# Moving one stage's late loads and the order of all steps in a fused three-stage attention kernel

## The chip, the cores and the metric

The kernel runs on the 8 NeuronCores of one Trainium2 chip. Each core works on one batch element and no core talks to another. Each core has a matrix engine (TensorE, PE in the profile; its weight loads are the row PEld), three engines for element-wise work (VectorE, DVE; ScalarE, ACT; GpSimd, POOL) and SyncE (SP), which here only issues DMA transfers. The metric is the device time of one execution in microseconds (us), read on the slowest core.

## The reference

For each of 8 batch elements, x (256 x 128) and a context (512 x 128) go through two layers. In the kernel these are three stages.

- **Stage A**, self attention: 16 heads of width 8 over x, a causal band of 64 keys with a slope per head, softmax, output projection, residual, layer norm.
- **Stage B**, cross attention from that result to the context (512 keys), residual, layer norm, then a feed-forward block (128 to 512 to 128, exact GELU), residual, layer norm.
- **Stage C**, the second layer: RMS norm of query and context, cross attention over the same 512 keys with a key mask, output projection, residual, RMS norm.

Everything is float32. In stages B and C the scores are made from operands that are split into bfloat16 parts, so that a product of parts carries float32 accuracy.

## The kernel before, in words

The 256 queries are two tiles (tile 0 and tile 1) of 128. Scores are made transposed, keys on the partitions, so that the exponentials can be weights for the values at once; the maximum over the keys is therefore found first, in a separate product with queries on the partitions (steps X), which DVE reduces. The maxima are transposed and added to the query operand (steps M), then come the scores (S, ACT takes the exponential) and the weighted values (P). R copies the raw sums out, D divides, W transposes, O projects and ends in a norm (N). K, Q, V are the projections, QS spreads the query parts over rows, CT and XT are transposes, BO and H make bias vectors, CN the norm of the context, T, U, F, G, Y the feed-forward block and the norms around it. WF and LW fold gains into weights on POOL; VZ fills the value tiles of a stage.

The order is written out by hand in ORDER (lines 63 to 77). A token such as `XB0.3@30` is step X of stage B, tile 0, index 3, with PSUM banks 3 and 0. `+2` puts two extra matmuls on zeros ahead of the step (`keep_warm`, line 372), which do nothing but keep PE busy. A small letter (`xB`) lets the other variant of the evacuation do the step: a lower-case x is one DVE reduction over both banks, an upper-case X is two; a lower-case m is emptied by ACT, an upper-case M by DVE. The class Plan turns this order into the numbers on which every engine waits. Each engine runs through the same list and does its part of each step, strictly in that order, so moving a step moves it on PE, ACT, DVE and POOL alike.

SP has its own short program (lines 301 to 346). It issues five early loads, waits for the first maxima of stage A, then issues four loads in a row: the constant rows of kstB, the last weights, the selector `sel` (768 KB) and the vectors `rows` (640 KB, every vector broadcast to 128 partitions). Then `stack_k` (line 309) writes the key parts of stage B to DRAM as they come and reads them back in another layout into kstB, which step X of stage B needs. After stage A's last P comes the feed-forward weight, and then the same for stage C. What POOL reads of `rows` waits on `rows_loaded`, as DVE's BO and last layer norm do.

The steps that the change and the prediction touch are in `own_maxima` (line 400), `own_scores` (431), `weighted_values` (474), `fill` (497) and the SP program.

Of the kernel before, what the change touches and what calls it, by code (L numbers as in the profile page):

```python
# [7 lines left out]
ALU = mybir.AluOpType  # L8
# [54 lines left out]
ORDER = """  # L63
KA@6+7 QA@2 VA@3 XA0.1@01 XA0.0@45 VZC CTB@6 XA1.1@23 KB@1 MA0@6 XA1.0@45 SA0.0@23 LWC SA0.1@56 WFB MA1@2 PA0.0 HB@0
CN PA0.1 PA0.2 PA0.3 BO@1 RA0 DA0@6+2 SA1.0@23 WA0@4 SA1.1@01 OA0@5 PA1.0 NA0 PA1.1 CTC@4 PA1.2 PA1.3 RA1 XTB0@2 DA1@4
QB0@3 WA1@1 OA1@5+4 NA1 QSB0.0@3 KC@2 xB0.1@56+1 XB0.0@01+1 XTB1@4 QB1@2+3 QSB0.1@6 XB0.2@45 VB@0 QSB1.1@2+1 XB0.3@30
mB0.0@1 QSB1.0@6 xB0.5@34 SB0.1@01+2 xB0.4@56 mB0.1@2 XB0.7@34 SB0.0@01+1 XB0.6@56+1 SB0.3@23 mB0.2@4 xB1.0@01+2
SB0.2@23 xB1.1@56 PB0.0 SB0.5@01 SB0.4@23 MB0.3@4 PB0.1 XB1.3@56 SB0.7@01 XB1.2@23 SB0.6@45 PB0.2 xB1.4@01 mB1.0@6 WFF
PB0.3 xB1.5@23 RB0 SB1.1@45 MB1.1@0 HF@1 DB0@6 SB1.0@23 XB1.7@01 WB0@4 SB1.2@56 SB1.3@23 MB1.2@4 OB0@0 SB1.5@56
SB1.4@01 NB0 xB1.6@23+1 PB1.0 TB0@6 UB0@4+2 MB1.3@6 SB1.6@23+3 FB0@6 GB0 SB1.7@01 PB1.1 PB1.2 PB1.3 YB0 RB1 XTC0@0  # L70
DB1@2 QC0@5 WB1@2 OB1@6+1 QSC0.0@1 QSC0.1@3 NB1 xC0.0@01 TB1@4 xC0.1@23+1 UB1@6+1 XC0.2@01 XC0.3@52 mC0.0@4+2 FB1@6
GB1 SC0.0@45+2 SC0.1@01+1 YB1 VC@6 xC0.5@45+2 xC0.4@23+2 XTC1@1 QC1@0+3 mC0.1@5 PC0.0 xC0.7@23 xC0.6@01 SC0.2@45
QSC1.0@6+1 SC0.3@23 MC0.2@5 QSC1.1@4 xC1.1@01 SC0.5@56 xC1.0@23+1 mC0.3@4 SC0.4@01 XC1.2@56 PC0.1 XC1.5@01 mC1.0@2+1
SC0.7@56 xC1.3@34 PC0.2 XC1.4@12 SC0.6@56 SC1.0@34+1 SC1.1@01 MC1.1@2 XC1.6@56 PC0.3 SC1.2@23 xC1.7@01 SC1.3@56
MC1.2@4+1 PC1.0 RC0 SC1.4@01 SC1.5@23 MC1.3@5+1 DC0@4+1 SC1.7@56 SC1.6@01 PC1.1 PC1.2 WC0@3 PC1.3 OC0@0 RC1 DC1@5+1
NC0 WC1@3+1 OC1@0+1 NC1
"""
# [80 lines left out]
def one_batch(nc, a, out, plan):  # L158
    STEPS, ACT_AT, DVE_AT, SPLIT_AT = plan.steps, plan.act_at, plan.dve_at, plan.split_at
    RAW_AT, BEFORE = plan.raw_at, plan.before  # L160

    with ExitStack() as ctx:
# [22 lines left out]
        first, second, cols = sb("first", [P, PAD + LQ + P]), sb("second", [P, 2 * P]), sb("cols", [P, 31])  # L185
# [45 lines left out]
        res_bias = sb("res_bias", [P, 2, D])  # L231
# [9 lines left out]
        marks_loaded, sel_loaded = sem("marks_loaded"), sem("sel_loaded")  # L241
        ctx_loaded, cross_loaded, last_loaded = sem("ctx_loaded"), sem("cross_loaded"), sem("last_loaded")
        feed_loaded, rows_loaded, mask_loaded = sem("feed_loaded"), sem("rows_loaded"), sem("mask_loaded")
        k_extra = {s: sem(f"k_extra_{s}") for s in "BC"}
# [15 lines left out]
        act_filled, act_emptied = sem("act_filled"), sem("act_emptied")  # L260
# [34 lines left out]
        def load_extra(eng, s):  # L295
            for g in range(2):
                eng.dma_start(kst[s][rows_in(g, 0, ROW_X), :, :],
                              a["c_extra"].rearrange("r (o k) -> r o k", o=1).to_broadcast([ROW_X, LOCAL, LK])
                              ).then_inc(k_extra[s], 16)

        @block.sync
        def _(sp):
# [6 lines left out]
            def stack_k(s):  # L309
# [8 lines left out]
                for half in range(2):  # L318
                    for g in range(2):
# [30 lines left out]
        def _(pe):  # L350
            met = {}

            def need(signal, value):

                if met.get(id(signal), 0) < value:
                    pe.wait_ge(signal, value)
                    met[id(signal)] = value
# [139 lines left out]
            def fill(step):  # L497
# [207 lines left out]
        def _(dve):  # L705
# [103 lines left out]
            def last_layer_norm(t, dst):  # L809
                at, steps, i = NORM_AT["F"], norm_steps[t], 2  # L810
                dve.wait_ge(rows_loaded, 16)
                nc.vector.scalar_tensor_tensor(z[:, t, :], y[:, t, :], bag[:, t, 0:1], gam[i], ALU.subtract, ALU.mult
                                               ).then_inc(steps, 1)
                dve.wait_ge(steps, at + 5)
                dve.wait_ge(power_done[t], POWER_AT["F"])
                nc.vector.scalar_tensor_tensor(dst, z[:, t, :], rs[:, t:t + 1], bet[i], ALU.mult, ALU.add
                                               ).then_inc(steps, 1)

            for step in STEPS:
# [20 lines left out]
                elif by_dve(step):  # L840
                    dve.wait_ge(dve_filled, DVE_AT[step.key] + 1)
                    src = banks_of(step.key)
                    if name == "BO":
                        dve.wait_ge(rows_loaded, 16)
                        nc.vector.tensor_tensor(bo2[:, :, :], src[:, 0:2 * D].rearrange("p (i d) -> p i d", d=D), bob,
# [50 lines left out]
        def _(pool):  # L896
# [80 lines left out]
            for step in STEPS:  # L977
# [176 lines left out]
```

## Time and profile before

| | us |
|---|---|
| time, median of 3 runs | 119.13 |
| time, lowest and highest | 117.95 and 119.14 |
| the profiled execution, its own time | 119.27 |
| its span, first to last instruction of the slowest core (core 2) | 117.5 |
| span of the fastest core (core 1) | 110.7 |
| PE busy | 103.8 (88% of the span) |
| DVE busy | 73.9 (63%) |
| ACT busy | 68.2 (58%) |
| POOL busy | 48.1 (41%) |

The span leaves out 1.8 us of the profiled execution's time. A matmul that is pipelined counts as busy until its modelled end, so 88% on PE is not 88% of what it could do. The strips of the page show the span in 40 slices of 2.9 us; a digit is a share in tenths, and in the row PEclk it is the clock that was granted to PE, where 9 stands for full speed (2.4 GHz) and 5 for half of it. The word "issue" in the chain of waits means time in which the engine waited for nothing that the profile shows.

### The profile page before, as it was taken

The page shows a single profiled execution, that of the slowest core. Times are in us where ns is not written, and L with a number is a line of the kernel's source. Part 1 is how long each engine was busy: PE and PEld are TensorE (multiplying, and loading weights), DVE is VectorE, ACT ScalarE, POOL GpSimd, SP SyncE. Part 2 cuts the span into 40 slices and gives each one's busy share as a digit, 9 for nine tenths or more (in the row PEclk, how much of TensorE's full clock was granted, in tenths as well). Part 3 has the DMA queues.
Part 4 walks back from the last instruction along what each step waited for, and adds up shares of the span by engine and source line. Part 5 has one row for each costly group of instructions (what it writes and reads, how often), then busy time and mean ns, then how long its engine had stood idle before and what let it go on. Part 6 is the DMA issues. An engine that isn't in the chain of part 4 may idle for free.

```text
span 117.5 us, 3974 instructions; the slowest of 8 cores (110.7 to 117.5 us)
## 1 busy us (share of the span) xinstructions
PE 103.8 (88%) x1698; PEld 68.3 (58%) x1698; DVE 73.9 (63%) x159; ACT 68.2 (58%) x112; POOL 48.1 (41%) x131
## 2 busy tenths in 40 slices
PE   6999995699988997899997999789999989999930
PEld 2777674557866374356665668454656645567610
DVE  5747647230215799996988515569868899853151
ACT  2281433104332657698869996358874985989300
POOL 7996199760040593335520603034154231630011
PEclk9999999555579999999999999999999999999997
DMA  3847998192007407480000000000000000000000
GB/s 94 160 131 117 214 362 293 25 210 51 0 0 221 54 6 273 132 142 0 6 0 0 6 0 6 0 0 0 6 0 0 0 6 0 6 3 6 0 22 22
DMA packets 5969, 7.56 MB, mean 64 GB/s; under 512 B 688, under 2 KB 5312, under 8 KB 5952
## 3 DMA queue, kind: packets, MB, share of 16 engines
q1 hardware_dynamic: 5488, 7.10, 23.7%
q8 instruction: 13, 0.21, 0.8%
q10 hardware_dynamic: 432, 0.21, 0.6%
q14 instruction: 4, 0.03, 0.1%
q0 software_dynamic: 32, 0.00, 0.0%
HBM read 5.59 MB, written 1.70 MB: 62 GB/s over the span
## 4 chain that ended last, share of the span: by engine, by line
PE 57%; DVE 24%; issue 8%; POOL 5%; ACT 3%; POOLq 1%; DVEq 0%
DVE negmax L743 16%; PE pv L491 11%; PE ps L375 8%; PE ps L450 5%; PE ps L469 5%; PE ps L397 4%; PE ps L425 4%; POOL rs L970 3%; PE ps L543 2%; PE ps L577 2%; PE ps L602 2%; PE ps L539 2%; PE ps L588 2%; PE ps L438 1%; PE ps L585 1%
## 5 line engine op out<-in xcount | busy, mean ns | idle before, releaser
L678 ACT ACTIVATE probs<-ps 128x1024 f32<-128x1024 f32 x36 | 35.4, 1024 | 12.8 <-PE ps L450 8.6
L743 DVE TENSOR_REDUCE negmax<-ps 128x1 f32<-128x512 f32 (+1 forms) x46 | 38.8, 893 | 2.9 <-PE ps L397 2.6
L491 PE MATMUL pv<-probs,vp 128*32 128x128 f32 (+1 forms) x640 | 20.9, 278 | 2.3 <-issue 2.3
L375 PE MATMUL ps<-idle 128*128 128x512 bf16 x56 | 19.6, 422 | 1.8 <-DVE idle L706 1.0
L970 POOL TENSOR_TENSOR rs<-ms,minushalf 128x1 f32<-128x1 f32 x10 | 5.6, 565 | 33.9 <-DVE ms L796 24.1
L491 PEld LDWEIGHTS pv<-probs,vp 128*32 128x32 f32 x640 | 16.3, 118 | 5.5 <-issue 4.4
L375 PEld LDWEIGHTS ps<-idle 128*128 128x128 bf16 x56 | 5.7, 111 | 6.8 <-issue 2.7
L675 ACT ACTIVATE qst<-ps,cols 128x512 bf16<-128x512 f32 x8 | 5.5, 688 | 3.8 <-PE ps L564 3.7
L684 ACT CAST qst<-ps 3x256 bf16<-3x256 f32 x16 | 5.7, 359 | 2.5 <-PE ps L577 2.3
L738 DVE TENSOR_REDUCE mz<-ps 128x8 f32<-128x1024 f32 x4 | 4.9, 1226 | 3.3 <-PE ps L425 3.2
L564 PE MATMUL ps<-qs,sel 128*128 128x128 bf16 x96 | 6.7, 219 | 0.2 <-DVE qs L772 0.2
L879 DVE TENSOR_TENSOR y<-ps,res 128x128 f32<-128x128 f32 x6 | 1.7, 290 | 8.0 <-PE ps L588 6.0
L955 POOL TENSOR_SCALAR mcap<-negmax 128x4 f32<-128x4 f32 x8 | 1.9, 237 | 11.3 <-DVE negmax L743 11.2
L469 PE MATMUL ps<-qst,kstB 64*128 64x128 bf16 x128 | 6.0, 218 | 0.5 <-ACT probs L678 0.3
L450 PEld LDWEIGHTS ps<-qz,kz 32*64 32x64 f32 x256 | 5.6, 176 | 1.2 <-issue 1.2
L450 PE MATMUL ps<-qz,kz 32*64 32x64 f32 x256 | 6.3, 266 | 0.0
L397 PE MATMUL ps<-kstC,qst 64*128 64x512 bf16 x32 | 6.0, 384 | 0.3 <-ACT probs L678 0.2
L397 PE MATMUL ps<-kstB,qst 64*128 64x512 bf16 x32 | 6.2, 385 | 0.1
L564 PEld LDWEIGHTS ps<-qs,sel 128*128 128x128 bf16 x96 | 5.8, 98 | 0.7 <-DVE qs L772 0.4
L469 PE MATMUL ps<-qst,kstC 64*128 64x128 bf16 x128 | 5.8, 218 | 0.4 <-DVE negmax L743 0.2
L632 ACT COPY raw<-pv 128x256 f32<-128x256 f32 x6 | 2.2, 372 | 6.8 <-PE pv L491 6.8
L469 PEld LDWEIGHTS ps<-qst,kstB 64*128 64x128 bf16 x128 | 3.8, 94 | 3.4 <-ACT probs L678 0.9
(143 smaller groups left out, 170.1 us busy)
## 6 DMA issues: line engine op xcount, KB each, us to landing
sel<-in_c_sel_dram SPq DMA_DIRECT2D x1, 768.0 KB, 7.0
kstB<-k_parts_B SPq DMA_DIRECT2D x4, 192.0 KB, 4.5
kstC<-k_parts_C SPq DMA_DIRECT2D x4, 192.0 KB, 3.9
rows<-in_vectors_dram SPq DMA_DIRECT2D x1, 640.0 KB, 8.2
feed<-in_feed_dram SPq DMA_DIRECT2D x1, 512.0 KB, 5.4
cross<-in_last_dram SPq DMA_DIRECT2D x1, 384.0 KB, 5.1
k_parts_B<-ksB SPq DMA_DIRECT2D x1, 384.0 KB, 6.5
k_parts_C<-ksC SPq DMA_DIRECT2D x1, 384.0 KB, 3.0
```

The source lines that it names most:

```text
L375: nc.tensor.matmul(dst.rearrange("p (a b) -> p a b", b=P), idle[:, :], idle[:, :].rearrange("p (o b) -> p o b", o=1).to_broadcast([P, 4, P ...
L397: nc.tensor.matmul(both[g], q[half_rows(g), n, :], k[half_rows(g), n, :], start=True, stop=True).then_inc(dve_filled, 1)
L450: mm = nc.tensor.matmul(dst[BLK * half:BLK * half + BLK, g, at:at + BLK], kz[rows, j, key:key + BLK], qz[rows, t, j, c * BLK:c * BLK + BLK ...
L469: mm = nc.tensor.matmul(dst[:, g, c * P:(c + 1) * P], k[half_rows(g), n, c * P:(c + 1) * P], q[half_rows(g), n, :], start=(c == 0), stop=( ...
L491: mm = nc.tensor.matmul(pv[32 * j:32 * j + 32, t, dst:dst + n], vp[i][:, 2 * t + c if s == "A" else c, 4 * quad + j, :], probs[t][:, src:s ...
L564: mm = nc.tensor.matmul(dst[:, j * P:(j + 1) * P], sel[:, 4 * n + j, part, :], qs[:, t, part, :], start=(j == 0 and part == 0), stop=(j == ...
L675: ins = nc.scalar.activation(qst[t][:, 4 * n:4 * n + 4, :], src.rearrange("p (l q) -> p l q", q=P), ACT.Identity, bias=one_rows)
L678: ins = nc.scalar.activation(probs[t][:, n * 1024:(n + 1) * 1024].rearrange("p (g n) -> p g n", g=2), src, ACT.Exp, scale=SCALE)
L684: ins = nc.scalar.copy(qst[t][mine, 2 * n:2 * n + 2, :], src[mine, 0:2 * P].rearrange("p (l q) -> p l q", q=P))
L738: nc.vector.tensor_reduce(to.rearrange("p j (g c) -> p g j c", c=32)[:, :, :, 0], banks_of(step.key).rearrange("p g (j k) -> p g j k", j=S ...
L743: return nc.vector.tensor_reduce(dst[..., n:n + 1], src, AX.X, ALU.max, negate=True)
L970: nc.gpsimd.tensor_tensor(rs[:, t:t + 1], ms[:, t:t + 1], minushalf[:, 0:1], ALU.pow).then_inc(power_done[t], 1)
```

## The change

The order of the steps is another one, with other PSUM banks and other numbers of extra matmuls (59 instead of 56). All 187 steps are there in both. In stage A, CTB, KB and HB come after SA0.0 (PE made them between its maxima before), SA1.0 is made ahead of all P of tile 0, and SA1.1 after OA0. WFB and LWC come later. Of the 32 X steps of stages B and C, 23 are now written with a small x, 18 before; of the 16 M steps, 7 with a small m, 8 before.

On SP the four loads and the feed-forward load become three portions. The first waits for the second product of maxima (XA0.0) and holds the last weights and four of the ten vectors. The second waits for SA0.0 and holds `sel`, the constant rows of kstB and `stack_k("B")`. The third waits for the last P of stage A, as before, and holds the feed-forward weights and the other six vectors. The vectors are reordered in the input for that, and their semaphore is split into `rows_first` and `rows_rest`. One POOL addition (`res_bias[:, 1, :]`) moves from BO to `fold_feed`.

```diff
-KA@6+7 QA@2 VA@3 XA0.1@01 XA0.0@45 VZC CTB@6 XA1.1@23 KB@1 MA0@6 XA1.0@45 SA0.0@23 LWC SA0.1@56 WFB MA1@2 PA0.0 HB@0
-CN PA0.1 PA0.2 PA0.3 BO@1 RA0 DA0@6+2 SA1.0@23 WA0@4 SA1.1@01 OA0@5 PA1.0 NA0 PA1.1 CTC@4 PA1.2 PA1.3 RA1 XTB0@2 DA1@4
-QB0@3 WA1@1 OA1@5+4 NA1 QSB0.0@3 KC@2 xB0.1@56+1 XB0.0@01+1 XTB1@4 QB1@2+3 QSB0.1@6 XB0.2@45 VB@0 QSB1.1@2+1 XB0.3@30
...
-MC1.2@4+1 PC1.0 RC0 SC1.4@01 SC1.5@23 MC1.3@5+1 DC0@4+1 SC1.7@56 SC1.6@01 PC1.1 PC1.2 WC0@3 PC1.3 OC0@0 RC1 DC1@5+1
-NC0 WC1@3+1 OC1@0+1 NC1
+KA@5+8 QA@4 VA@6+1 VZC XA0.1@01 XA0.0@34 XA1.1@56 MA0@4 XA1.0@01 SA0.0@56 CTB@3 CN MA1@2 HB@5+1 KB@4 SA0.1@23 SA1.0@01
+PA0.0 PA0.1 PA0.2 PA0.3 WFB RA0 BO@5 DA0@6 WA0@3+1 OA0@4+1 SA1.1@12 PA1.0 PA1.1 CTC@0+1 NA0 PA1.2 PA1.3 RA1 LWC XTB0@2
+DA1@1 QB0@6 WA1@5+2 OA1@4 NA1 QSB0.0@2 KC@4 XB0.0@30 XTB1@6+2 xB0.1@12+1 QB1@3+1 QSB0.1@6 VB@4 xB0.2@01 QSB1.1@3
...
+SC1.3@56 MC1.2@4 PC1.0 SC1.4@12 SC1.5@34 MC1.3@0 DC0@6 SC1.6@12 PC1.1 SC1.7@34 PC1.2 PC1.3 RC1 WC0@5 DC1@3+1 OC0@4
+WC1@0+3 OC1@5+1 NC0 NC1
...
-            sp.wait_ge(dve_filled, DVE_AT["X", "A", 0, 1] + 1)
-            load_extra(sp, "B")
-            sp.dma_start(cross[:, 3 * P:], a["last"]).then_inc(last_loaded, 16)
-            sp.dma_start(sel[:, :, :, :].rearrange("p l i n -> p (l i n)"), a["c_sel"]).then_inc(sel_loaded, 16)
-            sp.dma_start(rows[:, :, :], a["vectors"].rearrange("(o v) d -> o v d", o=1).to_broadcast([P, 10, D])
-                         ).then_inc(rows_loaded, 16)
+            def load_rows(first, last, loaded):
+                sp.dma_start(rows[:, first:last, :],
+                             a["vectors"][first:last, :].rearrange("(o v) d -> o v d", o=1
+                                                                   ).to_broadcast([P, last - first, D])
+                             ).then_inc(loaded, 16)
+
+            sp.wait_ge(dve_filled, DVE_AT[own_steps["X"][1]] + 1)
+            sp.dma_start(cross[:, 3 * P:], a["last"]).then_inc(last_loaded, 16)
+            load_rows(0, 4, rows_first)
+            sp.wait_ge(act_filled, ACT_AT[own_steps["S"][0]] + 1)
+            sp.dma_start(sel[:, :, :, :].rearrange("p l i n -> p (l i n)"), a["c_sel"]).then_inc(sel_loaded, 16)
+            load_extra(sp, "B")
             stack_k("B")
             sp.wait_ge(pv_done, BEFORE["R", "A", 1, 0]["P"])
             sp.dma_start(feed[:, :], a["feed"]).then_inc(feed_loaded, 16)
+            load_rows(4, 10, rows_rest)
             load_extra(sp, "C")
...
                 elif name == "M" and s == "A":
 
+                    need(ident_loaded, 16)
                     need(dve_emptied, max(DVE_AT["X", s, t, i] for i in range(2)) + 1)
...
             def fold_feed():
                 pool.wait_ge(feed_loaded, 16)
                 nc.gpsimd.tensor_scalar(w1_fold[:, :], w1, gain_cols[:, 1:2], None, ALU.mult).then_inc(fold1_made, 1)
+                pool.wait_ge(rows_rest, 16)
+                nc.gpsimd.tensor_tensor(res_bias[:, 1, :], bet[1], b2b, ALU.add).then_inc(res_bias_made, 1)
```

## Rows read from the trace of the kernel before

**Rows 1.** The page: busy time and instruction counts, and the strip of granted clock, core 2.

```profile
PE 103.8 (88%) x1698; PEld 68.3 (58%) x1698; DVE 73.9 (63%) x159; ACT 68.2 (58%) x112; POOL 48.1 (41%) x131
...
PEclk9999999555579999999999999999999999999997
```

**Rows 2.** Spans and mean granted clock of three of the eight cores.

```profile
core 1: 110.7 us, clock 0.998
core 2: 117.5 us, clock 0.935
...
core 5: 111.9 us, clock 1.000
```

**Rows 3.** Core 2, timeline of PE: start, length, operation, count, idle before.

```profile
18.82 0.42 PE L491 MATMUL pv<-probs,vp 128*32 128x64 f32 x14
21.59 1.22 PE L491 MATMUL pv<-probs,vp 128*32 128x64 f32 x34 [2.35 <-issue]
```

**Rows 4.** The same place on core 1 and on core 0.

```profile
20.12 0.72 PE L491 MATMUL pv<-probs,vp 128*32 128x64 f32 x34 [1.58 <-issue]
...
21.84 0.72 PE L491 MATMUL pv<-probs,vp 128*32 128x64 f32 x34 [2.81 <-issue]
```

**Rows 5.** DMA queues: whole span, then core 2 in 12:17.5 and in 19.2:19.4.

```profile
q8 instruction: 13, 0.21, 0.8%
...
q1 hardware_dynamic: 376, 1.66, 100.8%
...
q8 instruction: 1, 0.02, 29.0%
```

**Rows 6.** Core 2, timeline: the last of the four loads SP issues in a row.

```profile
10.45 0.43 SPq L330 DMA_DIRECT2D rows<-in_vectors_dram  x1
```

**Rows 7.** Timeline of PE: first product of stage B's maxima, core 2, then core 5.

```profile
39.08 0.39 PE L397 MATMUL ps<-kstB,qst 64*128 64x512 bf16 x2
...
33.52 0.39 PE L397 MATMUL ps<-kstB,qst 64*128 64x512 bf16 x2
```

**Rows 8.** Core 5, the chain that ended last: start, length, engine and line, count.

```profile
0.98 3.17 PE ps L375 x7
...
16.25 0.33 PE ps L438 x4
16.57 1.09 PE ps L450 x64
...
19.28 2.11 issue
...
22.75 0.43 PE ps L375 x2
```

**Rows 9.** Core 5, DVE's timeline: reduction of an XA step, addition of an MA step.

```profile
14.90 1.23 DVE L738 TENSOR_REDUCE mz<-ps 128x8 f32<-128x1024 f32 x1 [0.71 <-PE ps L425]
18.29 0.69 DVE L853 TENSOR_TENSOR qz<-ps,qz 128x512 f32<-128x512 f32 x1 [2.17 <-PE ps L571]
```

**Rows 10.** DMA issues of the page (KB, us to landing); core 2's issues of kstB.

```profile
kstB<-k_parts_B SPq DMA_DIRECT2D x4, 192.0 KB, 4.5
kstC<-k_parts_C SPq DMA_DIRECT2D x4, 192.0 KB, 3.9
...
L321 SPq DMA_DIRECT2D kstB<-k_parts_B x4: 325/444/455, 22.0 to 23.4; - x4
```

**Rows 11.** Groups by line and shape, core 2: maxima over two banks, over one.

```profile
L743 DVE TENSOR_REDUCE negmax<-ps 128x2 f32<-128x1024 f32 x18 | 21.6, 1222 | 1.7 <-PE ps L397 1.5
...
L743 DVE TENSOR_REDUCE negmax<-ps 128x1 f32<-128x512 f32 x28 | 17.6, 681 | 1.2 <-PE ps L397 1.1
```

**Rows 12.** Core 5, DVE's timeline: division of tile 1, behind tile 0's last norm.

```profile
106.04 0.17 DVE L778 TENSOR_SCALAR den<-ps 128x16 f32<-128x16 f32 x1
```

**Rows 13.** Core 2, POOL's timeline: last key part of stage B, then the gains.

```profile
16.29 1.16 POOL L1004 TENSOR_TENSOR ksB<-krB,ksB 128x512 bf16<-128x512 f32 x1
17.42 1.79 POOL L926 TENSOR_SCALAR w_last<-cross,cols 128x128 f32<-128x128 f32 x3
```

More of the change, by code:

```diff
@@ L69 @@
[L69 to L73, printed above, removed]
@@ new lines @@
+xB0.3@45 QSB1.0@6 xB0.5@23 mB0.0@0+1 xB0.4@56+1 SB0.1@01 mB0.1@2+1 XB0.7@34 SB0.0@01 xB0.6@56+1 SB0.3@23 mB0.2@4
+xB1.0@01 PB0.0 xB1.1@56 SB0.2@23 MB0.3@4+1 SB0.5@01 SB0.4@23 xB1.3@56 PB0.1 SB0.7@01 xB1.2@23 SB0.6@56 PB0.2 xB1.4@01
+mB1.0@4 xB1.5@23 PB0.3 RB0 SB1.1@45 MB1.1@0 HF@1 DB0@6 SB1.0@23 XB1.7@10 WB0@4+1 SB1.2@56 WFF MB1.2@2 SB1.3@34 OB0@1
+SB1.5@56 NB0 SB1.4@01+1 XB1.6@32 PB1.0 TB0@6 UB0@3+1 MB1.3@6+1 SB1.6@01+2 FB0@6 GB0 SB1.7@45 PB1.1 PB1.2 PB1.3 RB1 YB0
+XTC0@0+1 DB1@3 QC0@4+1 WB1@0 OB1@2+1 NB1 QSC0.0@0 xC0.0@23+2 TB1@6+2 xC0.1@45 xC0.2@01+1 UB1@2 QSC0.1@6 xC0.3@45
@@ L77 @@
+MC0.0@0 FB1@2 SC0.0@34+1 VC@0+1 SC0.1@12+3 GB1 YB1 xC0.5@56 XTC1@0+3 xC0.4@23 QC1@4+2 mC0.1@6 PC0.0 xC0.7@23 SC0.2@45
+xC0.6@01 QSC1.0@6 SC0.3@23 MC0.2@5 QSC1.1@4 xC1.1@01 SC0.5@56 XC1.0@23+1 mC0.3@4+2 SC0.4@01 XC1.2@56+2 PC0.1 xC1.5@01
+XC1.3@34 mC1.0@2 SC0.7@56+1 PC0.2 XC1.4@12 SC0.6@56 SC1.1@01 SC1.0@34 MC1.1@2 XC1.6@56 PC0.3 xC1.7@01 RC0 SC1.2@23
+SC1.3@56 MC1.2@4 PC1.0 SC1.4@12 SC1.5@34 MC1.3@0 DC0@6 SC1.6@12 PC1.1 SC1.7@34 PC1.2 PC1.3 RC1 WC0@5 DC1@3+1 OC0@4
+WC1@0+3 OC1@5+1 NC0 NC1
 """
@@ L160, in one_batch @@
     RAW_AT, BEFORE = plan.raw_at, plan.before
+    own_steps = {name: [s.key for s in STEPS if (s.name, s.stage) == (name, "A")] for name in "XS"}
     with ExitStack() as ctx:
@@ L221, in one_batch @@
         rows = sb("rows", [P, 10, D])
-        bob, b2b, gam, bet = rows[:, 0:2, :], rows[:, 2, :], [rows[:, 3 + i, :] for i in range(4)], \
-            [rows[:, 7 + i, :] for i in range(3)]
+        bob, b2b = rows[:, 0:2, :], rows[:, 4, :]
+        gam, bet = [rows[:, i, :] for i in (2, 5, 7, 9)], [rows[:, i, :] for i in (3, 6, 8)]
         kmu, kmask = sb("kmu", [1, LK], U8), sb("kmask", [1, LK], BF16)
@@ L242, in one_batch @@
         ctx_loaded, cross_loaded, last_loaded = sem("ctx_loaded"), sem("cross_loaded"), sem("last_loaded")
-        feed_loaded, rows_loaded, mask_loaded = sem("feed_loaded"), sem("rows_loaded"), sem("mask_loaded")
+        feed_loaded, rows_first, rows_rest, mask_loaded = (sem("feed_loaded"), sem("rows_first"), sem("rows_rest"),
+                                                           sem("mask_loaded"))
         k_extra = {s: sem(f"k_extra_{s}") for s in "BC"}
@@ L810, in last_layer_norm @@
                 at, steps, i = NORM_AT["F"], norm_steps[t], 2
-                dve.wait_ge(rows_loaded, 16)
+                dve.wait_ge(rows_rest, 16)
                 nc.vector.scalar_tensor_tensor(z[:, t, :], y[:, t, :], bag[:, t, 0:1], gam[i], ALU.subtract, ALU.mult
@@ L843, in _ @@
                     if name == "BO":
-                        dve.wait_ge(rows_loaded, 16)
+                        dve.wait_ge(rows_first, 16)
                         nc.vector.tensor_tensor(bo2[:, :, :], src[:, 0:2 * D].rearrange("p (i d) -> p i d", d=D), bob,
@@ L992, in _ @@
                         residual(tile, "A", x[0], bo2[:, 0, :])
-                    pool.wait_ge(rows_loaded, 16)
+                    pool.wait_ge(rows_first, 16)
                     nc.gpsimd.tensor_tensor(res_bias[:, 0, :], bet[0], bo2[:, 1, :], ALU.add).then_inc(res_bias_made, 1)
-                    nc.gpsimd.tensor_tensor(res_bias[:, 1, :], bet[1], b2b, ALU.add).then_inc(res_bias_made, 1)
                 elif name == "K" and s != "A":
@@ L1134 @@
     given["feed"] = np.concatenate([w1] + list(w2.reshape(FF // P, P, D)), 1)
-    given["vectors"] = np.stack(take("L0_xattn_sbo", "L0_xattn_cbo", "L0_xattn_b2", "L0_xattn_g1", "L0_xattn_g2",
-                                     "L0_xattn_g3", "L1_xattn_g_out", "L0_xattn_be1", "L0_xattn_be2",
-                                     "L0_xattn_be3"))
+    given["vectors"] = np.stack(take("L0_xattn_sbo", "L0_xattn_cbo", "L0_xattn_g1", "L0_xattn_be1", "L0_xattn_b2",
+                                     "L0_xattn_g2", "L0_xattn_be2", "L0_xattn_g3", "L0_xattn_be3",
+                                     "L1_xattn_g_out"))
     given.update(shape_constants())
```

3 lines of the change are left out of this document (removed).

## The prediction, before the changed kernel was run

> **What bounds the kernel now.** I read the cores first. Their spans differ by 6.8 us, and the long ones have the lower clock: core 2, which sets the time, has 117.5 us at 0.935, core 5 has 111.9 at full clock, core 1 110.7 [rows 2]. On the page's strip PE of core 2 falls to half speed (1.2 of 2.4 GHz) in slices 8 to 12, from about 20 to 34 us, and nowhere else before the end [rows 1]. So the question is what PE did ahead of it. The timeline shows the one large hole: PE stands still for 2.35 us, inside PA0.1, after 14 of its matmuls, and the cause given is "issue": no semaphore [rows 3]. The same hole, at the same matmul, is 1.58 us on core 1, 2.81 on core 0 and 2.11 on core 5 [rows 4, 8]. Equal place in the program at unequal times points to the program itself, that is, to code that has not arrived. The DMA queues agree: one queue is called instruction and moves 13 records of 16 KB (0.21 MB) [rows 5], and PE has 3,396 recorded instructions [rows 1], 261 to a record. On core 2 such a record is carried between 19.2 and 19.4 us, when PE has just stopped; from 12 to 17.5 the data queue alone keeps all 16 DMA engines busy (100.8%) and no instruction record is among it [rows 5]. That load is SP's: the last of four loads in a row was issued at 10.45 [rows 6]. The Trainium skill (Runtime: NRT & Kernel Launch, Instruction fetch mechanics) says code streams in 16 KiB blocks and that crossing into the next is mostly hidden; the block size agrees with the record, the hiding does not with 2.35 us.
>
> Two prices follow. The hole is 2.1 us on core 5. The half clock costs more: from the end of the hole to the first product of stage B's maxima it is 39.08 - 21.59 = 17.5 us on core 2 and 33.52 - 21.39 = 12.1 on core 5 [rows 3, 7, 8], so 5.4 us. From that product to the end both take the same, 117.5 - 39.1 = 111.9 - 33.5 = 78.4 us [rows 2, 7]. The time is therefore "arrival at stage B's maxima" plus 78.4.
>
> **The change, part by part.** *Portions.* I count recorded PE instructions in ORDER: an XA step has 72, an SA 136, a P of stage A 32, an extra matmul 2. The hole stands at 691, so the block before it ended near 430 and the next ends near 952. Before, 430 lay in SA0.0 and 691 in PA0.1. In the new order 430 lies in SA0.0 again, 691 in the middle of SA1.0, and 952 early in SA1.1. A block seems to be asked for when the one before it is entered, so the block from 691 is asked for in SA0.0. Then only the first portion (640 KB, of 2 MB before) has been issued; at the 0.30 MB per us of 12 to 17.5 us [rows 5] it is through in 2.1 us, before SA0.0. The second waits until SA0.0 is filled and comes behind the request. So the hole should go, -2.1 to -2.8 us, and the half clock with it, -5.4. Next late is the block from 952. It is asked for at about 20.5 us, beside `sel` and the key parts, and needed at about 25.5. On core 5 SA0.0 ended at 16.25 [rows 8], so the old request came at about 15.8, and PE resumed at 21.4: 5.6 us under full load. The new load there is about half, so I take 3.5 and no hole, with 0.6 to 1.4 us as the other end.
>
> *Order of stage A.* I lay out PE's work by the durations of core 5, since nothing else sits on its path. One more extra matmul at the start is 3.17/7 = 0.45 us, at the clock of the start, in V another 0.2 to 0.45 [rows 8]. XA1.1 no longer stands behind CTB. SA0.0 needs MA0 on DVE, behind three reductions of 1.23 and its own 0.69 [rows 9]: about 14.3. SA0.0 then ends at 15.4, CTB, MA1, HB and KB fill PE to 18.2. CN now runs on DVE ahead of MA1's addition and holds it to 18.3, which SA0.1 (for its bank) and SA1.0 need: no loss while KB covers it, up to 1 us where PE is early. SA0.1 and SA1.0 take 1.42 each [rows 8], to 21.3; four P and BO to 23.3. D, W and O of tile 0 then have nothing beside them but two extra matmuls: 0.7 and 0.3 us of PE idle, where SA1.0 and SA1.1 covered this before. SA1.1 runs at 25.4, CTC and the P's to 29.0, XTB0 to 29.3, against 29.15 before with its hole. From there QB0, QSB0.0, KC follow as before: first maxima product at 33.5. So in core 5's terms the order gives back what the hole cost (+2.1): 0.6 at the start, 1.0 in the idle of D, W, O, the rest in extra matmuls. I bound this arrival by 31.4 (only the hole goes) and 35.5 (each gap as wide again) and take 33.5.
>
> *Queues passed.* KB starts 5.3 us later, so `stack_k` does too. Before, the last key part was made at 17.45 [rows 13], the last issue of kstB was at 23.4 and took 4.5 to land: 27.9 [rows 10], 10.5 us later. Now POOL makes it at about 23.0 (KB's second copy at 19.8, three operations of up to 1.16 [rows 13]). By the old delays kstB lands at 33.4; with stage C's 3.9 for the same transfer [rows 10] and a quieter write, at 31.6. It is needed at 33.5: hidden, with 0.1 to 1.9 us of cover; without it each us late is a us. `sel` (issued at 15.5, needed at 31.7) has 9 us to spare. LWC puts 1.79 [rows 13] plus the mask's 0.6 on POOL after NA0, about 29 to 31.3, ahead of tile 1's power at 33: hidden by 1.7 us. WFB and the two residuals end about 0.6 us before O needs them. The moved `res_bias` addition and `rows_rest` are needed tens of us after their load: nothing. The third portion comes after kstB's issues: nothing. The wait for ident at MA0 is long met.
>
> *Stages B and C.* Five steps X become one reduction: 2 x 681 - 1222 = 140 ns each on DVE [rows 11], 0.7 in all; DVE leads in part of that time, so -0.3 (0 to -0.7). At the end DC1 is divided ahead of tile 0's norm: DVE did it at 106.04 [rows 12], 0.3 later than it could, and WC0 leaves the path of PC1.3: -0.4 together. For the other swaps no row gives a price: 0, between -0.8 and +0.8.
>
> **Sum.** Core 2: 117.5 - 5.4 (clock) - 2.35 (hole) + 2.1 (order) - 0.3 - 0.4 = 111.15. The profiled execution took 119.27, 1.8 above its span: 112.9, say **112.8 us**. That execution is 0.1 above the median of 119.13, so the sum needs no further shift: -5.3%. Terms at their ends give 110.5 to 115.2.
>
> **Rivals.** *Hole gone, half clock on some core nevertheless.* For it: D, W, O leave PE about 1 us idle in 2. Against: cores 1 and 5 stood 1.58 and 2.11 us still without falling. A short fall as on core 0 costs 2, a long one 5.4: 114.8 to 118.2, say 116.5.
>
> *The next block is late.* If the block from 952 is served as slowly as the old one (5.6 us, or on core 0 some 0.7 more), code is there at 26.1 to 26.9, up to 1.4 after its need, just behind the idle of D, W, O. With the half clock: 112.9 + 1.4 + 5.4 = 119.7, no change. For it: traffic at 20 us is not low. Against: most of it is out by 20.5.
>
> *The hole is not late code.* The same page gives PE a buffer of 128 KiB, 2,048 instructions; then a block asked for two blocks earlier could not be missing at 691. The hole would be something that the DMA load does to PE, and would come again with `sel` and the key parts after 16 us. The hole and the clock stay, the order's +2.1 comes on top: 119.3 + 2.1 - 0.7 = 120.7, slower. Against: it stands at one instruction on all cores, after loads that began at different times.
>
> *kstB is late*: it decides from 33.5 us on. 2 us late with PE idle at half clock afterwards is 112.9 + 2 + 5.4 = 120.3, slower by 1%; alone, without the clock, 2 us give 114.9.
>
> **Chances.** Forecast (110.5 to 115.2): 0.66. Half clock nevertheless: 0.14. Next block late: 0.09. kstB late with the clock: 0.03. Not late code: 0.06. Other, taken as slower: 0.02. From 110.5 to 118 lie the first two, 0.80, so that is the range. A measurement of this kernel can tell about 1% from no change. Faster by more than 1% are the first two, 0.80; within 1% the next two, 0.12; slower the rest, 0.08.
>
> **What would show it.** Right: no "issue" hole over 0.5 us on any core before 40 us; an instruction record carried at about 16 us; clock at full speed on all cores from 7 us to the end, spans within 1.5 us of each other; first maxima product at 33.5 on core 5; DVE without a wait for kstB. Wrong: a hole in SA1.0 or at the start of SA1.1, a strip with 5s on one core, PE waiting for the kstB transfer, or an arrival below 32, which would mean that I overpriced the new order.

## The result, and the profile after

The changed kernel takes 112.81 us, median of 4 runs (112.25 to 113.21), against 119.13 (117.95 to 119.23) for the kernel before on the same chip: a ratio of 0.950, with a 95% interval of 0.941 to 0.958. The profiled execution took 113.21, again 1.8 above its span of 111.4. The forecast was 112.8. On another chip, later, the same kernel took 113.88 (112.75 to 115.05) against 118.67, so how close the two numbers lie is partly luck of one chip. It is partly luck of two errors as well, as the point-by-point account below shows.

The page of the changed kernel, core 0, first its busy times and the strip of granted clock, and then the spans of five of the eight cores:

```profile
PE 98.3 (88%) x1701; PEld 63.6 (57%) x1701; DVE 72.8 (65%) x155; ACT 67.5 (61%) x110; POOL 47.7 (43%) x131
...
PEclk9999999999999999999999999999999999999999
```

```profile
core 0: 111.4 us, clock 1.000
core 1: 110.5 us, clock 0.992
core 2: 110.0 us, clock 0.989
...
core 4: 109.6 us, clock 1.000
core 5: 110.2 us, clock 0.990
```

Set beside [rows 1, 2], the 5s are gone from the strip and the spread of spans has shrunk from 6.8 to 1.8 us. The small losses of clock that are left (0.989 to 0.994 on five cores) lie in the last 1.4 to 2.3 us of the span. PE's busy time fell by 5.5 us with three more matmuls in it, because matmuls at half speed count as busy for longer (in the run with KB ahead, below, the 64 matmuls of a step of scores take 1.98 us at half clock, against 1.16 at full). A core that was undisturbed before gained little: core 1 went from 110.7 to 110.5, core 5 from 111.9 to 110.2. So most of the 6 us are the half clock that the slowest core no longer has.

Next, the place of the old hole. Core 5 of the changed kernel, timeline of PE (start, length, operation, count, idle before):

```profile
13.23 0.39 PE L447 MATMUL ps<-marks 64*128 64x256 bf16 x4
13.55 1.16 PE L459 MATMUL ps<-qz,kz 32*64 32x64 f32 x64
...
23.06 0.33 PE L595 MATMUL ps<-ident,att 128*128 128x128 f32 x1 [0.50 <-DVE att L795]
...
24.17 0.39 PE L447 MATMUL ps<-marks 64*128 64x256 bf16 x4
24.49 1.16 PE L459 MATMUL ps<-qz,kz 32*64 32x64 f32 x64
...
31.90 0.39 PE L406 MATMUL ps<-kstB,qst 64*128 64x512 bf16 x2
```

There is no "issue" of note where [rows 3, 4] had 1.58 to 2.81 us. The largest idle of this stage is D, W and O of tile 0, 0.50 us here in front of W, where 0.7 was forecast. Records are PE's matmuls and weight loads, counted from the start of the program. The step of scores that holds the start of the next block of code (record 946, at 24.6) runs through at 24.49. Of the code transfers, the DMA view of core 5 in 20.8 to 21.0 us shows one (queue, kind: records, MB, share of 16 engines):

```profile
q1 hardware_dynamic: 50, 0.05, 106.2%
q8 instruction: 1, 0.02, 30.8%
```

It is carried through full queues, but 3.7 us ahead of its use. On core 0 it comes much closer. The DMA view of 22.2 to 22.4 us, and the step of scores that needs the block:

```profile
q8 instruction: 1, 0.02, 32.6%
```

```profile
24.66 1.16 PE L459 MATMUL ps<-qz,kz 32*64 32x64 f32 x64
```

The record is carried at 22.3 and its first instruction starts at 24.8, 2.5 us later. In the runs below PE resumed 2.2 to 2.6 us behind such a record wherever it stood for one, so core 0 had at most 0.3 us to spare.

What sets the slowest core now is something else. The chain of waits of core 0 (start, length, what), and then DVE's timeline of the same core:

```profile
18.27 1.04 POOL cn L1022
19.31 1.13 POOL krB L1011
...
21.18 1.17 POOL ksB L1015
...
22.37 3.03 DMA k_parts_B<-ksB
...
25.41 0.32 SPq L323
...
25.78 1.54 SPq L323
...
27.84 6.16 DMA kstB<-k_parts_B
...
34.09 0.39 PE ps L406 x2
```

```profile
32.80 0.35 DVE L816 TENSOR_SCALAR x<-y,bag,rs 128x128 f32<-128x128 f32 x1 [0.69 <-POOL rs L982]
34.50 2.53 DVE L753 TENSOR_REDUCE negmax<-ps 128x1 f32<-128x512 f32 x3 [1.36 <-PE ps L406]
```

POOL splits the keys, SP writes the parts and reads them back, and the last of the four loads takes 6.16 us. PE waits 2.0 us for it and starts the first maxima product of stage B at 34.09. Seven cores started it between 31.35 and 32.51. DVE, which reduces the product, stood 1.36 us. Without DVE's 1.36 us core 0 would have ended at about 110.0 (an estimate: 111.4 less 1.36), among the others.

### The profile page after: what moved, and what is told of

It is laid out like the page before. It is cut to its first block, busy times and chain, and to the rows that moved or that the text cites. A ratio compares the mean times of both kernels' runs of the same rounds, so it can differ in the third digit from the quotient of the medians.

```text
span 111.4 us, 3977 instructions; the slowest of 8 cores (109.6 to 111.4 us)
## 1 busy us (share of the span) xinstructions
PE 98.3 (88%) x1701; PEld 63.6 (57%) x1701; DVE 72.8 (65%) x155; ACT 67.5 (61%) x110; POOL 47.7 (43%) x131
## 4 chain that ended last, share of the span: by engine, by line
PE 45%; DVE 19%; POOL 10%; DMA 8%; ACT 6%; issue 6%; SPq 2%; POOLq 1%; DVEq 0%
DVE negmax L753 8%; PE pv L500 7%; PE ps L384 7%; PE ps L406 7%; DMA kstB<-k_parts_B 6%; ACT probs L688 5%; PE ps L478 4%; PE ps L434 4%; PE ps L573 4%; POOL rs L982 3%; DMA k_parts_B<-ksB 3%; SPq L323 2%; PE ps L587 2%; PE ps L552 2%; PE ps L417 1%
## 5 line engine op out<-in xcount | busy, mean ns | idle before, releaser
L753 DVE TENSOR_REDUCE negmax<-ps 128x2 f32<-128x1024 f32 (+1 forms) x41 | 38.6, 986 | 4.1 <-PE ps L406 3.8
L384 PE MATMUL ps<-idle 128*128 128x512 bf16 x59 | 20.8, 417 | 1.4 <-DVE idle L716 1.0
L500 PE MATMUL pv<-probs,vp 128*32 128x128 f32 (+1 forms) x640 | 19.3, 264 | 0.1
L500 PEld LDWEIGHTS pv<-probs,vp 128*32 128x32 f32 x640 | 15.0, 109 | 2.8 <-issue 1.4
L478 PEld LDWEIGHTS ps<-qst,kstC 64*128 64x128 bf16 x128 | 3.8, 94 | 3.9 <-issue 1.3
L694 ACT CAST qst<-ps 3x256 bf16<-3x256 f32 x14 | 5.0, 360 | 1.6 <-PE ps L587 1.4
L863 DVE TENSOR_TENSOR qst<-ps,qst 128x256 bf16<-128x256 f32 x9 | 3.8, 418 | 3.5 <-PE ps L587 3.5
L971 POOL CAST mparts<-negmax 128x4 bf16<-128x4 f32 x8 | 1.6, 200 | 9.9 <-DVE negmax L753 8.5
L587 PE MATMUL ps<-marks,mparts 128*128 128x128 bf16 x32 | 4.5, 222 | 1.2 <-POOL mparts L976 0.9
```

The costliest lines, as they stand in the source:

```text
L384: nc.tensor.matmul(dst.rearrange("p (a b) -> p a b", b=P), idle[:, :], idle[:, :].rearrange("p (o b) -> p o b", o=1).to_broadcast([P, 4, P ...
L478: mm = nc.tensor.matmul(dst[:, g, c * P:(c + 1) * P], k[half_rows(g), n, c * P:(c + 1) * P], q[half_rows(g), n, :], start=(c == 0), stop=( ...
L500: mm = nc.tensor.matmul(pv[32 * j:32 * j + 32, t, dst:dst + n], vp[i][:, 2 * t + c if s == "A" else c, 4 * quad + j, :], probs[t][:, src:s ...
L587: mm = nc.tensor.matmul(dst[:, j * P:(j + 1) * P], mparts[t][:, 2 * n + j, :], identb, start=(j == 0), stop=(j == 1), skip_group_check=True)
L694: ins = nc.scalar.copy(qst[t][mine, 2 * n:2 * n + 2, :], src[mine, 0:2 * P].rearrange("p (l q) -> p l q", q=P))
L753: return nc.vector.tensor_reduce(dst[..., n:n + 1], src, AX.X, ALU.max, negate=True)
```

## The experiments

Times are medians of 4 to 10 executions, unless "one execution" is said; ratios are to the kernel before on the same chip, and the runs are on several chips. My theory: the hole is code that comes late at a fixed place of the program, and the portions only help if the order also moves what each block of code has to compete with. The rivals are those of the prediction, and what a run showed in between.

**New order, one portion.** All four loads are issued together again, after the first maxima, in the new order.

```diff
-            sp.wait_ge(dve_filled, DVE_AT[own_steps["X"][1]] + 1)
+            sp.wait_ge(dve_filled, DVE_AT[own_steps["X"][0]] + 1)
+            load_extra(sp, "B")
             sp.dma_start(cross[:, 3 * P:], a["last"]).then_inc(last_loaded, 16)
+            sp.dma_start(sel[:, :, :, :].rearrange("p l i n -> p (l i n)"), a["c_sel"]).then_inc(sel_loaded, 16)
             load_rows(0, 4, rows_first)
-            sp.wait_ge(act_filled, ACT_AT[own_steps["S"][0]] + 1)
-            sp.dma_start(sel[:, :, :, :].rearrange("p l i n -> p (l i n)"), a["c_sel"]).then_inc(sel_loaded, 16)
-            load_extra(sp, "B")
+            load_rows(4, 10, rows_rest)
             stack_k("B")
             sp.wait_ge(pv_done, BEFORE["R", "A", 1, 0]["P"])
             sp.dma_start(feed[:, :], a["feed"]).then_inc(feed_loaded, 16)
-            load_rows(4, 10, rows_rest)
```

> The new order, but the late loads of stage A go out in one portion after the first XA step, as before the change (rows still as two transfers). Theory (late code): the block of PE code that follows record 691 is asked for in SA0.0, at about 14.3 us, under the full 2 MB again, so it comes as late as before, 5.6 us or more: at 19.9 to 20.5. PE reaches record 691 in the middle of SA1.0 at about 19.7. So an issue hole of 0.2 to 1.5 us appears there, inside the matmuls of line 459 of SA1.0, and no longer in PA0.1; half clock on few cores or none: 113 to 115.5 us. Rival (the hole belongs to the step PA0.1 or to the load at 19 to 21 us, not to the code's place): the hole is in PA0.1 or nowhere. Rival (the order alone brings the gain): no hole, 112.8.

Measured: 114.73 us, ratio 0.961 (0.951 to 0.971). Core 0, timeline of PE:

```profile
18.57 0.57 PE L458 MATMUL ps<-qz,kz 32*64 32x64 f32 x23
20.92 1.20 PE L458 MATMUL ps<-qz,kz 32*64 32x64 f32 x41 [1.78 <-issue]
```

The hole is back, now inside SA1.0, which is other work on other tiles. Counted in PE's records it stands in front of the same one, 691, on seven of the eight cores (0.2 to 1.8 us of idle). So it belongs to the place in the code. The clock fell on two cores only. The new order with its loads in one portion already gives 3.9% (2.9 to 4.9), of 5.0% (4.2 to 5.9) for the whole change. What the order gives is time: the block in front, records 435 to 690, keeps PE for 3.6 us in the old order and for 5.6 us in the new one, on every core, since it now holds the matmuls of CTB and KB, which are few records that take long. The code behind it has 2.0 us more to arrive.

**Old order, portions.** ORDER as before, everything else as changed.

> The order of before, with the three portions. Theory (late code): record 691 is in PA0.1 again and its block is asked for in SA0.0 at about 15.8 us, before the second portion goes out at 16.3. The hole is gone (under 0.5 us), full clock on all cores, first product of stage B's maxima at about 31.4 us on a core like core 5, 78.4 to the end: span 109.8 to 110.5, time 111.3 to 112.5, as fast as the changed kernel or faster. Rival (the hole needs the new order to go): hole of 1.6 to 2.8 us in PA0.1, half clock on several cores, 118 to 119.5. Rival (kstB is late since the second portion holds its rows back): PE waits 1 to 2 us for the transfer of kstB, 113 to 114.

Measured: 117.59 us, ratio 0.985 (0.980 to 0.991). Core 7, timeline of PE:

```profile
23.15 0.45 PE L459 MATMUL ps<-qz,kz 32*64 32x64 f32 x13
26.66 0.63 PE L459 MATMUL ps<-qz,kz 32*64 32x64 f32 x15 [3.06 <-issue]
```

My expectation was wrong. The hole at 691 went (at most 0.35 us is left), but the next block of code, 255 records on at 946, became late: 1.3 to 3.1 us on all eight cores, with half clock on seven. That block is asked for at about 19 us, while the second portion and the key parts are on their way. SP comes to the key parts only behind the second portion, when all of them are made, and issues the three writes in one go. In the changed kernel POOL makes them later, one after another. SP's timeline, first core 7 of this run, then core 0 of the changed kernel (start, length, what, count):

```profile
18.59 1.57 SPq L316 DMA_DIRECT2D k_parts_B<-ksB  x3
```

```profile
18.37 4.33 SPq L316 DMA_DIRECT2D k_parts_B<-ksB  x3
```

Between the start of record 691 and the instruction record behind it, the queues moved 0.75 to 1.30 MB here and 0.19 to 0.47 MB in the changed kernel. So the portions alone move the load from one block to the next. The order alone makes the hole at 691 shorter; only with both are the two places free.

**Is it the place in the code?** The kernel before, with 28 extra matmuls of 128 columns in KA instead of 7 of 512: the same work on PE, 42 more records in front of the hole (one execution).

```diff
+            def keep_warm_small(dst, count):
+                for _ in range(count):
+                    nc.tensor.matmul(dst[:, 0:P], idle[:, :], idle[:, :], start=True, stop=True, skip_group_check=True)
...
-                keep_warm(dst, step.warm)
+                if step.key == STEPS[0].key:
+                    keep_warm_small(dst, 4 * step.warm)
+                else:
+                    keep_warm(dst, step.warm)
```

> The kernel of before with its first 7 extra matmuls of 512 columns replaced by 28 of 128 columns, the same work in 42 more recorded instructions. Theory (late code at a fixed place of the code): the hole stays at record 691 and so moves 42 records back in the program, from after the 14th recorded matmul of PA0.1 to after the 11th or 12th of PA0.0, on every core; its size 1 to 3 us, time as before, 117.5 to 120. Rival (the hole belongs to the step, its operands or its bank): it stays inside PA0.1, at record 733.

Measured: 120.2 us. Core 3, timeline of PE:

```profile
17.50 0.41 PE L495 MATMUL pv<-probs,vp 128*32 128x64 f32 x11
21.38 0.43 PE L495 MATMUL pv<-probs,vp 128*32 128x64 f32 x5 [3.46 <-issue]
```

With 42 more records ahead, the hole moved 42 records back, into PA0.0, and stayed in front of record 691 on all eight cores. The rival "not late code" falls: the program of the loads is the same, only the code of PE moved. The hole came earlier in time and grew to 2.5 to 3.5 us of idle, from 1.6 to 2.8.

The code transfers say the same. In all 39 holes at 691 or 946, in the kernel before and in five of the runs above and below, PE resumed 2.2 to 2.6 us behind the start of an instruction record (in the kernel before 2.2 to 2.4, on eight cores). Where next to nothing else was moved, the record followed the entry into the block before by 1.5 us or less; ahead of the old hole it followed by 2.8 to 4.0. Whether PE stands is thus the sum of that delay and some 2.3 us, against the time that the block before keeps PE.

**New stage A, old stages B and C.**

> Stage A of the changed kernel with its portions, all steps after KC in the order of before. It measures what the new order of stages B and C is worth. By the sum of the prediction (five more single reductions, the end without WC0 and the norm in the way) it is 0.7 us slower than the changed kernel: 113.5, and 112.8 to 114.3 with the other swaps. Rival: the two orders are worth the same, 112.8 within 0.3.

Measured: 114.04 us (112.52 to 114.27), ratio 0.956 (0.945 to 0.966); 113.5 was expected. Two of eight cores are disturbed in the profile. Core 1 (111.7 us) waited 1.7 us for kstB; of core 3 (112.4 us) the timeline of PE:

```profile
24.27 0.34 PE L457 MATMUL ps<-qz,kz 32*64 32x64 f32 x8
25.05 1.36 PE L457 MATMUL ps<-qz,kz 32*64 32x64 f32 x56 [0.43 <-issue]
```

That is the block of record 946 again, late by 0.43 us, and this core then ran at half clock from 25.6 to 29.0. Up to here stage A is the same as in the changed kernel, so the changed kernel has hardly any margin at this place. The undisturbed cores have 110.0 to 110.9 against 109.6 to 110.8: stages B and C gain a few tenths at most, and the run can't tell how much.

**Stage A rearranged further: KB ahead.** CTB in front of MA0 and KB in front of SA0.0, so that the key parts are ready earlier.

```diff
-XA1.1@56 MA0@4 XA1.0@01 SA0.0@56 CTB@3 CN MA1@2 HB@5+1 KB@4 SA0.1@23
+XA1.1@56 CTB@3 MA0@4 XA1.0@01 KB@4 SA0.0@56 CN MA1@2 HB@5+1 SA0.1@23
```

> The changed kernel with CTB and KB ahead of SA0.0 (CTB before MA0, KB after XA1.0), so that the key parts of stage B are made about 3 us earlier and kstB lands earlier. Theory (on the slowest core the time is set by kstB's transfer, 2.0 us on core 0 in the profile): no wait for that transfer on any core, the slowest span falls by 0.5 to 1 us, 111.8 to 112.4; KB's two matmuls move SA0.0 1.1 to 1.7 us later but PE has the same work before XTB0. Rival (that wait is rare and another core is as slow): 112.6 to 113.0. Rival (SA0.0 later makes the loads and DVE later): 113 to 114.

Measured: 118.52 us, ratio 1.004 (0.999 to 1.009): the whole gain is gone, where 114 was the most that I had allowed for. Core 0, timeline of PE, and the page's strip:

```profile
20.60 0.61 PE L447 MATMUL ps<-marks 64*128 64x256 bf16 x4 [2.20 <-DVE qz L863]
...
PEclk9999998555999999999999999999999999999997
```

Here PE waits 2.20 us on a semaphore, for DVE's addition of MA1 that stands behind CN, since KB no longer fills that time. The clock then falls on all eight cores. No block of code was late here. The cover that the prediction named ("no loss while KB covers it") was real, and its loss costs far more than the "up to 1 us" written there, since the clock was not in that price.

**The same with CN behind HB.**

```diff
-SA0.0@56 CN MA1@2 HB@5+1 SA0.1@23
+SA0.0@56 MA1@2 HB@5+1 CN SA0.1@23
```

> As the run with CTB and KB ahead of SA0.0, but CN now after HB, so that DVE adds MA1 before it does CN's 2.3 us. Theory (that run stood 2.45 us since nothing on PE covered CN on DVE, and the clock fell on that): no PE gap over 1 us around record 500, full clock on all cores, the key parts of stage B are ready about 3 us earlier and no core waits for kstB: 111.8 to 112.6. Rival (KB ahead of SA0.0 is itself the loss, as SA0.0, the second portion and the code block come later): still 114 or more, with a hole at record 691 or 946.

Measured: 117.25 us, ratio 0.984 (0.975 to 0.993), as the rival had it. The wait for DVE is gone, but the block at 946 is late by 0.9 to 2.1 us on seven cores, and the clock falls on three of them. Core 0, timeline of PE, and then SP's writes of the key parts:

```profile
25.95 1.04 PE L459 MATMUL ps<-qz,kz 32*64 32x64 f32 x56 [1.47 <-issue]
```

```profile
17.78 1.64 SPq L316 DMA_DIRECT2D k_parts_B<-ksB  x3
```

The block is asked for no later than in the changed kernel: record 691 starts at 19.0 to 20.4 us here and at 19.0 to 20.2 there. But with KB ahead the key parts are made before SP comes to them, and the three writes go out in one go again, as in the old order with portions; 0.7 to 1.2 MB pass before the instruction record. Three moved steps took away 4 of the 6 us.

**Is it the third portion that delays kstB?** The third portion waits until kstB has landed.

```diff
             sp.wait_ge(pv_done, BEFORE["R", "A", 1, 0]["P"])
+            sp.wait_ge(k_stacked["B"], 64)
             sp.dma_start(feed[:, :], a["feed"]).then_inc(feed_loaded, 16)
```

> The changed kernel with one wait more on SP: the third portion (feed-forward weights, six vectors, rows of kstC) goes out only after kstB has landed. Theory (on a core like core 0 the transfer of kstB took 6.2 us instead of about 3.9 since the third portion shared the DMA engines with it): landing of kstB is 3 to 4.5 us on every core, no wait of PE for it over 0.5 us, slowest span down by 0 to 1 us: 111.9 to 112.8. Rival (the other cores' traffic or the late key parts are the cause): a core still waits 1 to 2 us, 112.5 to 113.2.

Measured: 112.62 us (112.32 to 112.81), ratio 0.945 (0.939 to 0.951). No core waited for kstB. The time alone can't be told from that of the changed kernel, whose ratio was 0.950 (0.941 to 0.958).

**Fewer extra matmuls at the start.** `KA@5+7` and `VA@6` for `KA@5+8` and `VA@6+1` (one execution).

> The changed kernel with 7 extra matmuls ahead of KA instead of 8 and none in V. The prediction put 0.65 to 0.9 us of the new order's cost there. If that was right, the first XA step ends 0.65 to 0.9 us earlier than 8.5 us on a core like core 5. Rival (the first XA step waits for DVE's kz and ACT's qz anyway, as its 1.19 us instead of 1.10 suggest): it ends at 8.2 to 8.6, little or nothing earlier, and the arrival at stage B's maxima moves by less than 0.3 us.

Measured: 112.54 us. Core 5, timeline of PE in the run with fewer, and then in the changed kernel:

```profile
7.37 1.17 PE L434 MATMUL ps<-kz,qz 32*64 32x128 f32 x32
8.47 0.41 PE L417 MATMUL ps<-marks 64*64 64x512 bf16 x4
```

```profile
7.36 1.19 PE L434 MATMUL ps<-kz,qz 32*64 32x128 f32 x32
8.48 0.41 PE L417 MATMUL ps<-marks 64*64 64x512 bf16 x4
```

The first XA step comes at the same time with and without them. The two extra matmuls that the forecast priced at 0.65 to 0.9 us cost 0.01: the step needs `kz` and `qz`, and ACT writes the last of `qz` until 7.95 and 7.96 in the two.

**The changed kernel again, and both last edits together**, on the same chip, six executions each.

> The changed kernel as it is, beside the next one on the same chip. Both theories: 112.4 to 113.2 us; full clock on every core. Theory that the 2.0 us wait for the kstB load on core 0 was chance of that run's transfers: the wait appears on another core, on another number of cores or on none. Theory that core 0 always has it: first B-maxima product on core 0 at 34 us again and on the other cores at 31.3 to 32.5.

> The changed kernel with the third portion's transfers behind the landing of the kstB load, and seven extra matmuls in KA instead of eight and none in VA. If the two singly measured steps add up (112.62 with the wait, 112.54 with fewer extra matmuls, 112.81 without either): 112.3 us, a ratio of 0.996 to the changed kernel on the same chip, which five rounds may just not tell from 1. If the third portion was what made kstB late, no core waits over 0.3 us for kstB; if it was not, at least one core waits 0.5 us or more. Rival: with fewer extra matmuls in the first steps a clock fall comes on some core before 20 us, and the time is 113.5 or more.

Measured: the changed kernel 113.88 us (112.75 to 115.05), more than the 112.4 to 113.2 expected, with both edits 112.26 (111.97 to 112.43). The two ranges don't touch; the version with both is 1.4% below the changed kernel and 5.4% below the kernel before (118.67 there). Against the kernel before, each edit alone comes to the same 5.5% on another chip, one of them in a single execution, so this version isn't shown to be the fastest. In its six executions no core had a span over 110.6 us or a clock under 0.989; the changed kernel's slowest cores had 110.9 to 113.3, and in three of its six executions the slowest core had a clock of 0.970 or 0.982, so there the clock fell for a while. What set that off is not known, as those executions have no trace. Core 0 of the changed kernel waited again, and no core of the other did; the two kernels' core 0, timeline of PE:

```profile
34.81 0.39 PE L406 MATMUL ps<-kstB,qst 64*128 64x512 bf16 x2 [2.10 <-DMA kstB<-k_parts_B]
```

```profile
31.51 0.39 PE L407 MATMUL ps<-kstB,qst 64*128 64x512 bf16 x2
```

The time from issue to landing of kstB's four loads in 22 to 34 us, first core 0 of the changed kernel, then core 2 of the version with both, where they took longest:

```profile
DMA to landing us min/median/max: 2.9/4.6/6.5
```

```profile
DMA to landing us min/median/max: 3.0/3.9/4.5
```

Over all cores: without the new wait the longest of the four loads took 5.2 us or more on 9 of 24 cores (two profiles of the changed kernel and one of the version with fewer extra matmuls), with it on 1 of 16. Counted from the end of the issue, which itself varies by over 1 us, the longest was 4.3 us in the 16 cores with the wait, and more on 9 of the 24 without it, up to 6.1. So the third portion does take time from kstB. The four cores that waited 0.4 us or more for kstB (core 0 of the changed kernel twice, core 2 beside it in the second run, core 5 with fewer extra matmuls) are also those that issued the first of these loads late, at 25.4 to 25.8 us against 24.3 on core 5. So both a late issue and a slow landing were present each time. With the wait no core issued its first load later than 25.3, so part of what these runs gained may be chance. How the 1.6 us divide between the two edits, and between the waits for kstB and the falls of the clock, was not measured.

## Why the prediction was right or wrong, point by point

1. **The half clock is what core 2 has too much (-5.4).** Held. All cores lie between 109.6 and 111.4 us, and in four executions on this chip no core has a clock under 0.989. On the second chip it fell in three of six executions, for far less time than before (0.970 and 0.982, against 0.935).
2. **The hole is late code, and goes (-2.35).** Held, by the run that moved the code and the one with one portion. The hole followed record 691 twice. From the start of the block before to PE's resumption it took 5.2 to 6.4 us in the kernel before. The Trainium skill (Runtime: NRT & Kernel Launch, Instruction fetch mechanics) gives PE a buffer of 128 KiB in one place and in another describes the buffer as two lines of one block each, filled in sequence. The second fits these runs, in which each block is carried after the one before it is entered. On "mostly hidden" the idle of 0.9 to 3.5 us decides, measured at blocks that came late under load.
3. **The first portion is through before the request.** Held. The instruction record was carried at 15.0 us on core 5 (16 was forecast), at 14.6 to 15.9 on all. But the portions are only half of the reason: the new order also gives this block 2.0 us more, which the prediction does not name.
4. **The next block (946; I wrote 952) has 0.6 to 1.4 us in hand.** Held in the changed kernel, with less margin than the chance of 0.09 suggested: at most 0.3 us to spare on core 0, 0.43 us late on one core with the same stage A, 1.3 to 3.1 in the old order, 0.9 to 2.1 with KB ahead. (Blocks are 255 or 256 records, not 261, as I had divided.) The mechanism of this rival is real and is what makes the order count. I had seen the portions as the remedy and the order as a cost of 2.1 us; in fact the portions without the order give 1.5%.
5. **The order costs +2.1 (arrival 33.5 on core 5).** This step failed. The first product came at 31.90. Before [rows 7], it came at 33.52 with a hole of 2.11, so without the hole at 31.41: the order cost 0.5, not 2.1. Of the 1.6 us too much, 0.7 lie at the start (SA0.0 ends at 14.7, not at 15.4); the rest is small differences up to XTB0, which runs at 27.5 and not at 29.0. DVE's timeline on core 5 of the changed kernel:

```profile
8.61 1.23 DVE L748 TENSOR_REDUCE mz<-ps 128x8 f32<-128x1024 f32 x1 [1.48 <-PE ps L434]
9.99 2.60 DVE L748 TENSOR_REDUCE mz<-ps 128x8 f32<-128x1024 f32 x2 [0.16 <-PE ps L434]
12.50 0.68 DVE L863 TENSOR_TENSOR qz<-ps,qz 128x512 f32<-128x512 f32 x1
```

   Three reductions and MA0's addition stand in a row, as laid out. But the addition ends at 13.18 and not at 14.3, because the first reduction starts at 8.61 (8.69 before), with the two extra matmuls in front of it: the 0.65 to 0.9 us for them were hidden. SA0.0 starts at 13.23, against 14.76 before: the gap that CTB made between the maxima is gone, a gain that the laying out had in it and that the price of the extra matmuls took back. D, W and O were priced at 1.0 us of idle; their two gaps are 0.50 and 0.14. My own test ("an arrival below 32 would mean that I overpriced the new order") came out so.
6. **The arrival of the product is the path.** Only in part. DVE takes up the product on core 5 at 32.89, a microsecond after it, because it normalizes tile 1 first. The same in the kernel before (core 5, timeline of DVE, first line before, second after):

```profile
34.29 1.81 DVE L743 TENSOR_REDUCE negmax<-ps 128x2 f32<-128x1024 f32 x2
```

```profile
32.89 1.28 DVE L753 TENSOR_REDUCE negmax<-ps 128x1 f32<-128x512 f32 x2
```

So DVE gained 1.4 us where PE gained 1.6, and the first 0.6 us of a wait for kstB cost nothing: PE waited 0.95, 1.99 and 2.10 us on three cores, and DVE stood 0.32, 1.36 and 1.46. "Without it each us late is a us" was too strict.

7. **kstB is hidden.** Failed on the slowest core. It was to land at 31.6 to 33.4 and be needed at 33.5. With 5. overpriced, the need came at about 32. Six cores had the landing at 29.8 to 31.5, earlier than I had worked out, and core 2 at 31.8; on core 0 it came at 34.0. From that core's own normalization at 32.80 DVE would have started at about 33.1; it started at 34.50, so the wait cost DVE 1.4 us. The steps of the working that missed are "the third portion comes after kstB's issues: nothing" (loads issued later took time from one that was under way: it took 6.2 and 6.5 us on the two cores that waited longest) and the use of one core's landing time for all. The rival with this name gave 114.9 for 2 us late without the clock, and its mechanism is part of what happened. PE waiting for kstB was one of the signs that I had named for being wrong, and an arrival below 32 another; both came.
8. **Stages B and C, -0.7.** Too much. From the first reduction to the end core 5 took 111.9 - 34.3 = 77.6 us before and 110.2 - 32.9 = 77.3 after: -0.3, which is what I gave to the five reductions alone. The 0.4 at the end did not show.

**Why the number fits.** The forecast is right by its number, and its largest terms, hole and clock, are right by their cause; two of its steps missed. The sum had 111.15 for the span, and 111.4 was measured. By the steps: order -1.6 on PE, of which 1.4 reach DVE, kstB +1.4, stages B and C +0.4, make +0.4 on the forecast, against +0.25 measured. The total is right because an overpriced order and a missed wait cancel. The seven cores without the wait ended at 109.6 to 110.8, below the forecast.

## What to carry to other kernels

This program gets its code in blocks while it runs, and the DMA queues decide whether a block comes in time: here the places lay at records 691 and 946 of PE, and the next one, 1202, showed 0.3 to 0.7 us of idle on one to three cores of three runs (one portion, CN behind HB, third portion waiting). Find them in the program, and look at two things: what is in the queues when the block before is entered, and how long that block keeps PE. When loads are moved away from one such place, look at the next one, as the order of the work decides which block meets which load. And where the slowest of many cores sets the time, a wait that one core in eight has is worth an edit: the last version here was 1.4% faster than the changed kernel, though the median of the eight spans in their profiled executions differs by only 0.5 us (109.9 and 110.4).

## What the runs showed that I had not expected

- **An ordinary wait drops the clock as late code does.** 2.20 us behind DVE, with 0.56 us of idle shortly before, did so on all eight cores. But the length of the stand alone doesn't decide: 1.58, 1.92, 2.08 and 2.11 us passed without a fall in the kernel before, where 2.03 us on core 6 had one, and so did 2.0 and 2.1 us at 32 us in the changed one, while core 4 of the run with one portion fell after 1.0 us and core 3 of the run with old stages B and C after 0.50 and 0.43 us, one soon after the other. What else decides is open.
- **One DMA issue on SP can take 1.5 us.** One of kstB's four issues took 1.54 us on core 0, where two others took 0.32 and 0.45. Every core of this execution has one that takes 1.2 to 1.9; on core 2 of the version with both edits all four took 0.32 to 0.45. What makes the difference is open.
- **A hole of the same block grows when the block is needed earlier.** With 42 more records ahead of it, it was 2.5 to 3.5 us in place of 1.6 to 2.8, and the clock fell on eight cores in place of four, with 120.2 us in one execution, against 117.9 to 119.7 for the kernel before on that chip.
